# Row-group batches for weight spreads and output biases, strided sums of squares, and earlier projections

## What was changed

Spreads and biases take four 32-row groups of the array in one batch: `wts4` repeats the 16 weights of a token four times at a distance of 32, its transposes give a `wfm` with the same 16 rows in each of four row groups, and `Esel` and `bO` hold matrix `4*i+j` at rows `32*j`. `bO` itself is made in four column groups. Four banks (3 to 6) go round instead of three; the mean moves to bank 7. Second-half hidden groups alternate with output groups. Projections are issued in the order of `PROJ_AT`. The seven adds of squares become two `reduce_sum` over halves of the tokens. The mean and the mean square are taken after the fourth and the sixth pair of the second half.

```diff
-SPREAD_AT = [(0,), (1, 2), (3,), (4,), (5,), (6,), (7,), ()]
+SPREAD_AT = {0: 0, 3: 1}
+PROJ_AT = [(), (0,), (1, 2), (), (3,), (4, 5), (6, 7), ()]
...
-                i = e.matmul(bank[4 + half][0:16, :], bTb[:, c * 16:(c + 1) * 16],
-                             WOTb[:, c * D + half * 512:c * D + (half + 1) * 512], start=(c == 0),
-                             stop=(c == NCH - 1))
-            i.then_inc(S["t_bO"], 1)
+                for j in range(4):
+                    dc = 4 * half + j
+                    i = e.matmul(bank[4][32 * j:32 * j + 32, half * 128:(half + 1) * 128],
+                                 bTb[:, c * 32:(c + 1) * 32], WOTb[:, c * D + dc * 128:c * D + (dc + 1) * 128],
+                                 start=(c == 0), stop=(c == NCH - 1), tile_position=(0, 32 * j))
+        i.then_inc(S["t_bO"], 1)
...
-            if g >= 3:
-                e.wait_ge(S["v_ev"], g - 2)
-            return 3 + g % 3
+            if g >= 4:
+                e.wait_ge(S["v_ev"], g - 3)
+            return 3 + g % 4
...
-        def spread(s, kc):
-            k = v_bank(vslot(s, "wr", kc))
-            e.matmul(bank[k], rch(Eselb, kc, 128), wfm, start=True, stop=True).then_inc(S["v_mm"], 1)
+        def spread(s, i):
+            for j in range(4):
+                k = v_bank(vslot(s, "wr", 4 * i + j))
+                e.matmul(bank[k], Eselb[32 * j:32 * j + 32, i * 128:(i + 1) * 128], wfm[32 * j:32 * j + 32, :],
+                         start=True, stop=True, tile_position=(32 * j, 0)).then_inc(S["v_mm"], 1)
+        def out_bias(s, i):
+            for j in range(4):
+                k = v_bank(vslot(s, "out", 4 * i + j))
+                e.matmul(bank[k], bO[32 * j:32 * j + 32, i * 128:(i + 1) * 128], wfm[32 * j:32 * j + 32, :],
+                         start=True, stop=False, tile_position=(32 * j, 0))
         def out_group(s, dc):
-            k = v_bank(vslot(s, "out", dc))
-            e.matmul(bank[k], bO[:, dc * 128:(dc + 1) * 128], wfm, start=True, stop=False)
+            k = 3 + vslot(s, "out", dc) % 4
...
-                i = e.transpose(bank16[2][0:16, k * 128:(k + 1) * 128],
-                                wts[:, k * 16:(k + 1) * 16], identb)
+                i = e.transpose(bank16[2][:, k * 128:(k + 1) * 128],
+                                wts4[:, k * 128:(k + 1) * 128], identb)
...
-            if s >= 1:
-                for dc in range(NCH):
-                    out_group(s - 1, dc)
-            for jc in range(NCH):
+                if s >= 1 and jc in SPREAD_AT:
+                    e.wait_ge(S["wfm"], s)
+                    spread(s - 1, SPREAD_AT[jc])
+                if more:
+                    for k in PROJ_AT[jc]:
+                        proj(s + 1, k)
+            for jc in range(NCH):
+                if s >= 1:
+                    if jc % 4 == 0:
+                        out_bias(s - 1, jc // 4)
+                    out_group(s - 1, jc)
                 h_group(s, 1, jc)
...
-                    if more:
-                        stats(s + 1)
+                if more and jc == 3:
+                    mean(s + 1)
+                if more and jc == 5:
+                    squares(s + 1)
...
-                if last and kc >= 4:
-                    if kc == 4:
-                        e.wait_ge(S["wfm"], s + 1)
-                    spread(s, 2 * (kc - 4))
-                    spread(s, 2 * (kc - 4) + 1)
+                if last and kc in (5, 7):
+                    e.wait_ge(S["wfm"], s + 1)
+                    spread(s, (kc - 5) // 2)
         for dc in range(NCH):
+            if dc % 4 == 0:
+                out_bias(NT - 1, dc // 4)
             out_group(NT - 1, dc)
...
+            e.tensor_copy(wts4.rearrange("p (k c e) -> p k c e", k=4, c=4)[:, :, :, 0:16],
+                          wts.rearrange("p (k e) -> p k e", k=4).unsqueeze(2).broadcast_to(
+                              [128, 4, 4, 16])).then_inc(S["wts"], 1)
+        def add_squares(s, half):
+            e.wait_ge(S["sq"], NCH * (s + 1))
+            e.wait_ge(S["ln"], s)
+            part = slice(half * 256, (half + 1) * 256)
+            e.reduce_sum(varb[:, part], yn[s % 2].rearrange("p (c t) -> p t c", c=NCH)[:, part, :],
+                         AX.X).then_inc(S["sumS"], 1)
```

More of the change, by code:

```diff
@@ L52, in _host_prep @@
     w["U"] = _pack_cm(u)
-    w["bT"] = _pack_cm(np.concatenate([g["L0_ffn_b_fwd"].T, g["L0_ffn_b_inv"].T], axis=1))
+    bt = np.zeros((D, 32), dtype=np.float32)
+    bt[:, 0:16] = np.concatenate([g["L0_ffn_b_fwd"].T, g["L0_ffn_b_inv"].T], axis=1)
+    w["bT"] = _pack_cm(bt)
     r2t = _pack_cm(np.ascontiguousarray(g["L0_ffn_router_w2"].T)).reshape(128, NCH, KEXP)
@@ L71, in _host_prep @@
     w["alpha"] = np.ascontiguousarray(np.repeat(alpha, 128).reshape(128, 1))
-    w["alpha16"] = np.concatenate([np.ones(8, np.float32), np.repeat(alpha, 8)]).reshape(16, 1)
+    al = np.zeros((4, 32, 1), dtype=np.float32)
+    al[:, 0:8] = 1.0
+    al[:, 8:16] = alpha
+    w["alpha16"] = al.reshape(128, 1)
     w["ident"] = np.eye(128, dtype=np.float32)
@@ L81, in _host_prep @@
     w["nvinv"] = nv.reshape(128, -1)
-    esel = np.zeros((128, NCH, 128), dtype=np.float32)
+    esel = np.zeros((4, 32, 2, 128), dtype=np.float32)
     for kc in range(NCH):
         for p in range(128):
-            esel[2 * kc + p // 64, kc, p] = 1.0
-    w["Esel"] = esel.reshape(128, -1)
+            esel[kc % 4, 2 * kc + p // 64, kc // 4, p] = 1.0
+    w["Esel"] = esel.reshape(128, 256)
     return xs, w
@@ L106, in _vorder @@
         for k in range(NCH):
-            if s >= 1:
-                order += [(s - 1, "wr", w) for w in SPREAD_AT[k]]
+            if s >= 1 and k in SPREAD_AT:
+                order += [(s - 1, "wr", 4 * SPREAD_AT[k] + j) for j in range(4)]
             if s + 1 < NT:
-                order.append((s + 1, "proj", k))
+                order += [(s + 1, "proj", p) for p in PROJ_AT[k]]
         if s >= 1:
@@ L114, in _vorder @@
             order += [(s, "yw", k), (s, "xv", k)]
-            if s + 1 == NT and k >= 4:
-                order += [(s, "wr", 2 * (k - 4)), (s, "wr", 2 * (k - 4) + 1)]
+            if s + 1 == NT and k in (5, 7):
+                order += [(s, "wr", 2 * (k - 5) + j) for j in range(4)]
     order += [(NT - 1, "out", k) for k in range(NCH)]
@@ L137, in build_program @@
         ("WINT", [128, NCH * D]), ("R1T", [128, NCH * D]), ("WOT", [128, NCH * D]),
-        ("U", [128, NCH * D]), ("bT", [128, NCH * 16]), ("R2", [128, 2 * NCH * 32]),
+        ("U", [128, NCH * D]), ("bT", [128, NCH * 32]), ("R2", [128, 2 * NCH * 32]),
         ("Vf", [128, NCH * KR]), ("Wf", [128, NCH * KR]),
@@ L141, in build_program @@
         ("gamma", [128, 8]), ("r1b", [128, 8]), ("temp", [128, 1]),
-        ("r2b", [128, 1]), ("eb", [128, 1]), ("alpha", [128, 1]), ("alpha16", [16, 1]),
+        ("r2b", [128, 1]), ("eb", [128, 1]), ("alpha", [128, 1]), ("alpha16", [128, 1]),
         ("ident", [128, 128]), ("mask", [128, 128]), ("nvinv", [128, NT * 8]),
-        ("Esel", [128, NCH * 128]), ("sel", [128, 16]),
+        ("Esel", [128, 256]), ("sel", [128, 16]),
     ]:
@@ L163, in build_program @@
     selS = sb("selS", [128, 16], F32)
-    Eselb = sb("Eselb", [128, NCH * 128], BF16)
-    bO = sb("bO", [128, D], BF16)
+    Eselb = sb("Eselb", [128, 256], BF16)
+    bO = sb("bO", [128, 256], BF16)
     wfm = sb("wfm", [128, TILE], BF16)
@@ L169, in build_program @@
     ssb0 = sb("ssb0", [128, TILE], F32)
-    bTb = sb("bTb", [128, NCH * 16], BF16)
+    bTb = sb("bTb", [128, NCH * 32], BF16)
     identb = sb("identb", [128, 128], BF16)
@@ L188, in build_program @@
     alphaS = sb("alphaS", [128, 1], F32)
-    alpha16 = sb("alpha16S", [16, 1], F32)
+    alpha16 = sb("alpha16S", [128, 1], F32)
     nqk = sb("nqk", [128, 2 * NT], F32)
@@ L200, in build_program @@
     wts = sb("wts", [128, 64], BF16)
+    wts4 = sb("wts4", [128, 512], BF16)
     SBUF_TOP = 229344
@@ L268, in build_program @@
         "var", "ln", "rstd", "cen", "norm", "h_mm", "gelu", "lg_mm", "lg_ev", "lt", "smax", "ssub", "sexp",
-        "ssum", "srec", "snv", "wts", "wt", "wfm", "v_mm", "v_ev", "carry",
+        "ssum", "srec", "snv", "wprod", "wts", "wt", "wfm", "v_mm", "v_ev", "carry",
     )
@@ L382, in tensor_program @@
         e.wait_ge(S["wat"], 2)
-        e.wait_ge(S["bO"], 2)
+        e.wait_ge(S["bO"], 1)
         for oc in range(NCH):
@@ L443, in proj, with mean, squares @@
                      start=True, stop=True).then_inc(S["v_mm"], 1)
-        def stats(s):
+        def mean(s):
             e.wait_ge(S["splitM"], s)
-            e.wait_ge(S["cen"], NCH * s)
-            e.matmul(bank[6], negid, hiM, start=True, stop=False)
-            e.matmul(bank[6], negid, loM, start=False, stop=True).then_inc(S["negm"], 1)
+            e.wait_ge(S["var"], s)
+            e.matmul(bank[7], negid, hiM, start=True, stop=False)
+            e.matmul(bank[7], negid, loM, start=False, stop=True).then_inc(S["negm"], 1)
+        def squares(s):
```

(68 more changed lines are left out.)

## The computation

```python
# x: (8, 4096, 1024); layer norm before each half
x = x + attn(layernorm(x))      # attention over the channels of 8 heads, one 16x16 matrix per head
x = x + ffn(layernorm(x))

def _fused_branch(Q, K, V, W, U, b, r1, rb1, r2, rb2, eb):      # 8 experts, rank 64
    xV = einsum('btd,kdr->btkr', Q, V)
    yW = einsum('btd,kdr->btkr', K, W)
    prod = xV * cumsum(yW, axis=1)
    h = gelu(Q @ r1.T + rb1)
    weights = softmax(h @ r2.T + rb2 + eb)
    out = einsum('btkr,kdr->btd', prod * weights[..., None], U) + weights @ b
    return out / n_valid[None, :, None]
# ffn: Q = x @ W_Q.T, K = x @ W_K.T, invQ = Q @ W_inv.T, invK = K @ W_inv.T
#      out = (branch(Q, K, ...) + alpha * branch(invQ, invK, ...)) @ W_O.T
```

## Where the time went without the edit

| | before |
|---|---|
| median time (runs 936.41, 937.77, 1083.41) | 937.77 us |
| profiled execution, its own time | 937.98 us |
| its span on the slowest core (core 6) | 936.2 us |
| granted TensorE clock, core 6 | 0.991 |
| busy over the span: PE, DVE, ACT, POOL | 890.8, 409.5, 261.5, 230.6 us |
| 510 to 610 us: busy PE, DVE, ACT, POOL | 99.26, 55.06, 25.83, 34.18 us |
| 880 to 936.2 us: busy PE | 49.33 of 56.20 us |
| chain that ended last: PE | 90% |
| spreads (L466), biases (L470): share of that chain | 1%, 2% |
| evictions on DVE, 128x512 (L691, L739, L666): mean of one | 685, 688, 681 ns |

### Its profile

How to read it: one execution, slowest core, us unless ns; L and a number is a source line. 1 busy time by engine, 2 the same in 40 slices (tenths; PEclk the granted TensorE clock), 3 DMA queues, 4 the chain that set the end, 5 groups by cost and what they waited for, 6 DMA issues and landing times.

```text
span 936.2 us, 12385 instructions; the slowest of 8 cores (929.6 to 936.2 us)
## 1 busy us (share of the span) xinstructions
PE 890.8 (95%) x4212; PEld 403.9 (43%) x4297; DVE 409.5 (44%) x656; ACT 261.5 (28%) x389; POOL 230.6 (25%) x203
## 2 busy tenths in 40 slices
PE   2699998999999999999999999999999999999997
PEld 0244443444444344444444444444444444444443
DVE  1333322313322536726725653672672565353263
ACT  2567331331111531330412313133041231311200
POOL 1001000000000562425508225252540822520000
PEclk9799998999999999999999999999999999999999
DMA  9579999124624000130040022013004002001002
GB/s 171 87 127 138 168 212 170 23 46 78 103 60 165 1 1 0 46 135 1 1 180 1 1 90 90 1 46 135 1 1 181 1 1 91 1 1 55 36 1 90
DMA packets 10892, 64.08 MB, mean 68 GB/s; under 512 B 2512, under 2 KB 2896, under 8 KB 7248
## 3 DMA queue, kind: packets, MB, share of 16 engines
q0 software_dynamic: 3456, 27.99, 18.2%
q1 hardware_dynamic: 7376, 35.31, 10.1%
HBM read 74.50 MB, written 16.78 MB: 97 GB/s over the span
## 4 chain that ended last, share of the span: by engine, by line
PE 90%; DMA 5%; DVE 2%; ACT 1%; issue 1%; DVEq 0%; ACTq 0%; POOLq 0%
PE pb L426 23%; PE pb L460 23%; PE pb L340 17%; PE pb L474 12%; PE pb L294 4%; DMA WQb<-WQ 4%; PE pb L276 3%; DMA x<-xT 2%; PE pb L470 2%; PE pb L466 1%; PE pb L442 1%; PE pb L436 1%; ACT xsq L796 1%; PE pb L481 1%; DVE cumS L685 1%
## 5 line engine op out<-in xcount | busy, mean ns | idle before, releaser
L891 ACT ACTIVATE hsb<-pb,r1bS 128x512 bf16<-128x512 f32 x128 | 87.8, 687 | 228.5 <-PE pb L426 224.6
L460 PE MATMUL pb<-yn,R1Tb 128*128 128x512 bf16 x500 | 120.3, 379 | 2.4 <-DVE cumS L685 1.7
L426 PE MATMUL pb<-yn,AhF 128*128 128x512 bf16 x501 | 119.9, 379 | 2.0 <-DVE R1Tb L592 1.1
L474 PE MATMUL pb<-P,UO 128*128 128x512 bf16 x501 | 119.2, 379 | 0.4
L426 PE MATMUL pb<-yn,AhI 128*128 128x512 bf16 x502 | 114.0, 379 | 0.5
L1005 POOL TENSOR_TENSOR yn<-ybuf,accM 128x512 bf16<-128x512 f32 x56 | 69.0, 1270 | 156.3 <-ACT accM L911 156.3
L674 DVE TENSOR_TENSOR_SCAN cumS<-onesCol,carry,pb 128x512 f32<-128x512 f32 x56 | 71.6, 1279 | 79.6 <-PE pb L460 79.6
L460 PEld LDWEIGHTS pb<-yn,R1Tb 128*128 128x128 bf16 x512 | 49.8, 99 | 60.9 <-issue 3.1
L474 PEld LDWEIGHTS pb<-P,UO 128*128 128x128 bf16 x512 | 50.1, 98 | 60.2
L426 PEld LDWEIGHTS pb<-yn,AhF 128*128 128x128 bf16 x512 | 49.3, 98 | 61.3 <-issue 2.9
L426 PEld LDWEIGHTS pb<-yn,AhI 128*128 128x128 bf16 x512 | 49.4, 98 | 60.3 <-issue 2.0
(11 more groups left out here) (178 smaller groups left out, 943.5 us busy)
## 6 DMA issues: line engine op xcount, KB each, us to landing
ybuf<-xT SPq DMA_DIRECT2D x8, 2048.0 KB, 8.6
outT<-ybuf SPq DMA_DIRECT2D x32, 512.0 KB, 2.6
x<-xT POOLq DMA_DIRECT2D x8, 1024.0 KB, 12.2
Ub<-U POOLq DMA_DIRECT2D x1, 2048.0 KB, 22.4
WOTb<-WOT POOLq DMA_DIRECT2D x1, 2048.0 KB, 34.1
R1Tb<-R1T POOLq DMA_DIRECT2D x1, 2048.0 KB, 46.4
WQb<-WQ POOLq DMA_DIRECT2D x1, 2048.0 KB, 34.2
WINTb<-WINT POOLq DMA_DIRECT2D x1, 2048.0 KB, 21.9
```

Source lines behind the costliest of these rows:

```text
L426: i = e.matmul(bank[n % 2], w[:, c * D + jc * 128:c * D + (jc + 1) * 128], rch(yn[s % 2], c), start=(c == 0), stop=(c == NCH - 1))
L460: i = e.matmul(bank[k], w[:, c * KR + (kc % 4) * 128:c * KR + (kc % 4 + 1) * 128], rch(yn[s % 2], c), start=(c == 0), stop=(c == NCH - 1))
L474: i = e.matmul(bank[k], UO[:, kc * D + dc * 128:kc * D + (dc + 1) * 128], rch(P2, kc), start=False, stop=(kc == NCH - 1))
L891: e.activation(hsb[n % 6], bank[n % 2], AF.Gelu, bias=r1bS[:, k % 8:k % 8 + 1]).then_inc(S["gelu"], 1)
```

## A guess before measuring

The prediction took TensorE to bound the main loop: 14.2 us saved by batches, less 3 us in the last step and 1 us for bank waits, 10 to 11 us, put at 12 for possibly cheaper batches: 925.5 us, range 917 to 933.

## Timing with the edit

The edit saved 0.99% of the run time.

| | before | after |
|---|---|---|
| median time | 937.52 us | 927.87 us (925.81 to 929.4, 4 runs) |
| ratio to before, 95% interval | | 0.9901, 0.9888 to 0.9914 |
| profiled execution, span of its slowest core | 937.98, 936.2 us | 925.81, 924.2 us |
| slowest core: first to last transposes of the weights | 530.4 us | 517.5 us |
| slowest core: last of these transposes to the end | 38.7 us | 40.1 us |

The kernel became faster by 1.0%, 8.1 to 10.5 us. Some executions have one die at a lower granted clock throughout; these executions and dies are left out of every number here.

What follows compares the result with a forecast made beforehand.

Steps and rivals of the forecast that it cites:

- TensorE bounds the loop: Main loop: TensorE busy over 99% at granted clock 1.00; shortening its stream shortens the kernel if evictions keep up.
- the sums and the earlier projections cost nothing: Beside TensorE: two reductions replace seven adds of 0.69 us, projections move ahead by one group; counted as 0.
- A batch of four costs what the four matmuls for the logits on four column groups cost: Spreads and biases: 32 batches at 0.42 us, 13.4 us, replace 128 single matmuls, 27.6 us; saving 14.2 us.
- the skill's figure: Spread and bias batches: 3.07 for four row tiles (K=32, N=512) would make them 9.0 us, saving 18.6.
- The last step loses about 3 us in waits for four evictions: Last step: four evictions of 0.69 us must end first and the batch waits for the product before; about 3 us more.
- The second spread batch might wait 0.2 us a step for its four banks: Each step: second spread batch needs four banks just emptied; up to 0.2 us a step, so 1 us.
- The sum: Whole kernel: -14.2 + 3 + 1, a change of -10 to -11 us.
- batches possibly cheaper than the logits': Spread and bias batches: possibly cheaper than the logits' batch of 0.42 us, so the total was put at -12 us.
- The forecast of 925.5 us: Whole kernel: predicted time 925.5 us, range 917 to 933; within 2% of before given 0.86.

## Looking back

### Why the prediction was right

The main cause of the gain of 9.65 us is that the four matmuls of a batch run at once on four groups of 32 rows of the array, in a loop in which TensorE hardly waits. The loop is measured as seven steps, from the first to the last transposes of the expert weights: 530.4 us before and 517.5 us after. With the spreads and biases alone put back to one by one over all rows, the new order kept, the kernel took 936.54 us, and the seven steps 528.9 us. With the same 32-row matmuls all on one row group it took 944.74 us, and the seven steps 534.8 us.

- *TensorE bounds the loop, and what it saves there shortens the kernel; the sums and the earlier projections cost nothing.* Right, but for a small wait: PE is busy 100.00 of 100 us in the loop after, and the sums don't hold it up. By the starts of its matmuls one hidden group in each step waits for the first GELU on ScalarE, 0.57 us in seven steps. The prediction took the seven adds that the two sums replace to be 0.69 us each; six of them took 0.81 us.
- *A batch of four costs what the four matmuls for the logits on four column groups cost, 0.42 us, and 32 of them save 14.2 us.* The price is right to the digit: 0.42 us by the starts, against 0.86 us for four single matmuls. The 28 batches in the loop gave 11.4 us when they were taken out; the four in the last step gave nothing, since waits took the saving.
- *By the skill's figure a batch would be cheaper.* The Trainium skill, page "TensorE: Matmul & The Clock Gate", section "Measured speedup vs the span model", has 3.07 for four row tiles. Here it is 0.86 / 0.42 = 2.1 for a batch between full-array matmuls, and about 4 for a batch directly behind another: with every batch issued twice, the second added only 0.20 us. The difference is a price of 0.2 us for the change of shape, from full-array matmuls to row groups and back. The Trainium skill, page "TensorEngine Tiling (Array Packing)", section "Key Properties", says that changing the tiling mode drains TensorE; the 0.2 us fits that, though no trace here shows the drain itself.
- *The last step loses about 3 us in waits for four evictions.* Right in kind. On a core whose clock held, the waits are 5.6 us (1.35 at the first batch, 3.2 at the second with its biases, 1.0 at the second biases) against 3.3 us before, 2.3 us more; together with the matmuls saved the end, from the last transposes on, is as long as before, 38.8 against 38.7 us.
- *The second spread batch might wait 0.2 us a step for its four banks.* Wrong, but small: it takes the same 0.42 us as the first and waits for nothing.
- *The sum is 14.2 us saved less 3 and 1 us lost, 10 to 11 us; with batches possibly cheaper than the logits', 12 us.* The last step took the forecast further from the result: the batches were not cheaper, and the sum itself was nearer to the 9.65 us measured.

Four things were not in that sum, one gain and three losses. The transposes of the weights now have 128 output rows instead of 16 and cost 0.22 us instead of 0.41 us by the starts, 1.3 us gained in seven steps; that nearly covers the 1.5 us that are left of the loop's gain with single spreads and biases. The wait for the GELU took 0.57 us back. In the last step the granted clock fell to 0.50 on four of eight cores, worth 1.3 to 3 us there; as the time is that of the slowest core, it shows. Filling the waits with idle full-array matmuls kept the clock at 1.00 on cores 4 to 7, of which two fell without it, and gave 925.7 us. With spreads and biases of the last step in batches of two, most of the waits and the fall went, for 924.37 us.

The fourth is the making of `bO` in four column groups, ahead of the loop. Its matmuls take 1.08 us instead of 3.62, but TensorE then waits 2.4 to 5.3 us for a weight transfer, the clock falls to 0.50 on six of eight cores, where before it fell on one, and the next 16 matmuls take 5.0 to 5.3 us instead of 3.61, some 1.4 to 1.7 us lost. No run changed this alone, so its cost in the kernel's time is not shown. On the slowest core of the two profiled executions it hardly shows, since that core lost its clock there before as well.

The forecast of 925.5 us was 2.4 us low. That the sum lies so near the 9.65 us is in part luck: it had 1 us for a wait of the second spread batch that didn't come and 0.7 us too much for the waits of the last step, and these and the cheaper transposes stand against the losses that it left out. The loop's 12.9 us less 1.3 to 3 us at the end and 1.4 to 1.7 us ahead of it is 8.2 to 10.2 us, an estimate from these rows that holds the 9.65 us. The executions without a trace fit it: over its whole span the slowest core had a mean granted clock of 0.987 to 0.990 in all four executions after, and of 0.993 to 0.995 in the twelve executions of the kernel before that were timed beside the experiments. The part ahead of the loop also varies by some 9 us from core to core, and how much of that falls to the slowest core stays open.

### What to carry over

Small-K matmuls (few rows of the array in use) between full-array ones gain by running on several row groups, but each change of shape costs about 0.2 us here. Two batches side by side would pay it once; the run with every batch twice shows the price, but no run here does it with two different batches, which need eight empty banks. Batches of four want four empty banks at once; that is free where the evicting engine has time, and costs where nothing else is left to do, so the last step wants smaller batches. Work made shorter ahead of a wait for a transfer gains nothing, and here the longer wait went with a lower clock behind it. When a loop is to be judged, measure it between two events of the same kind on every core, not by the kernel's time alone.

### What was unexpected in the hardware

- The granted clock fell to 0.50 in the last step during 32-row matmuls at a pitch of 0.60 us, on four of eight cores with the batches on four row groups and on five of eight with all on one row group, while 128-row matmuls at that same pitch kept it at 1.00 on all eight. The Trainium skill, page "TensorE: Matmul & The Clock Gate", section "What's actually happening", says that the clock is set by how busy TensorE has been recently; that alone does not tell these runs apart.
- Four transposes with 16 output columns of weights cost 0.41 us, with 128 columns 0.22 us. The 0.2 us between them is what a change of shape costs for row groups; that the narrow ones pay it for the same reason is not shown.
- A sum over eight bf16 elements that lie 1 KB apart took 3.67 us for 2048 elements, 1.8 ns each, and two of them 7.3 us against about 5.6 us for the seven contiguous adds (one of 0.68 us, six of 0.81). It cost nothing here, since DVE had the time.
